# Queries and keys in 32 rows a head in plain fp32 instead of high and low parts

## The edit

Each head gets 32 columns in the staging tiles: 16 numbers and 16 zeros, in fp32. Four heads fill one transpose, so the queries of a sequence take four transposes instead of eight, the keys one instead of two, and each result leaves PSUM in half as many copies. The cuts in high and low parts are gone from VectorE, ScalarE and GpSimd. Head group g lies in rows 32g to 32g+31 of both transposed tiles, and a score is an fp32 product of these 32 rows. The scores of two groups are issued one behind the other, and then their two masks.

```diff
-        qst = sb("qst", [P, 2, 2, HEADS, 4 * HD], F32R)
-        kst = sb("kst", [P, 2, 2, KVH, 4 * HD], F32R)
+        qst = sb("qst", [P, 2, 2, HEADS * HP])
+        kst = sb("kst", [P, 2, 2, KVH * HP])
-        kpad = sb("kpad", [P, 2, KVH, P], F32R)
-        qT = sb("qT", [P, 2, 2, REP * P], F32R)
+        kT = sb("kT", [P, 2, P])
+        qT = sb("qT", [P, 2, REP * P])
...
-                    q_hi, q_lo, _ = q_stage(p % 2)
-                    pool.wait_ge(q_high_ready, p + 1)
-                    nc.gpsimd.tensor_tensor(q_lo, q_n, q_hi[:, :, 0].bitcast(F32),
-                                            ALU.subtract).then_inc(q_low_ready, 1)
...
             def q_transposes(p, a):
-                for pr in range(2):
-                    m = 4 * p + 2 * a + pr
-                    if pr == 0:
-                        pe.wait_ge(q_low_ready, p + 1)
-                        pe.wait_ge(q_blanks_ready, 2)
-                    if m >= 2:
-                        pe.wait_ge(q_copied, m - 1)
-                    for j in range(REP):
-                        two = qst[:, p % 2, a, 4 * j + 2 * pr:4 * j + 2 * pr + 2, :].rearrange("p s c -> p (s c)")
-                        last = nc.tensor.transpose(ps[:, Q_BANK + pr, j * P:(j + 1) * P], two.bitcast(F32), ident)
-                    last.then_inc(q_transposed, 1)
+                pe.wait_ge(staged, STAGE_STEPS * (p + 1))
+                pe.wait_ge(blanks_ready, 2)
+                if p >= 1:
+                    pe.wait_ge(q_copied, 2 * (p - 1) + a + 1)
+                for j in range(REP):
+                    last = nc.tensor.transpose(ps[:, Q_BANK + a, j * P:(j + 1) * P],
+                                               qst[:, p % 2, a, j * P:(j + 1) * P], ident)
+                last.then_inc(q_transposed, 1)
...
             def scores(p, a, groups):
                 for g in groups:
...
-                    o = bank(S_BANK + g % 2)
-                    nc.tensor.matmul(o, kpad[:, a, g, :], qT[:, a, g // 2, :], start=True, stop=False)
-
-                    nc.tensor.matmul(o, cb[:, B_ID:B_ID + P], cb[:, B_MASK:B_MASK + REP * P],
+                    r = slice(HP * g, HP * g + HP)
+                    nc.tensor.matmul(bank(S_BANK + g % 2), kT[r, a, :], qT[r, a, :], start=True, stop=False)
+                for g in groups:
+                    nc.tensor.matmul(bank(S_BANK + g % 2), cb[:, B_ID:B_ID + P], cb[:, B_MASK:B_MASK + REP * P],
                                      start=False, stop=True).then_inc(scores_ready, 1)
...
             def q_copies(p, a):
-                for pr in range(2):
-                    m = 4 * p + 2 * a + pr
-                    act.wait_ge(q_transposed, m + 1)
-                    if p >= 1:
-                        act.wait_ge(scores_ready, 8 * (p - 1) + 4 * a + 2 * pr + 2)
-                    copy(qT[:, a, pr, :], bank(Q_BANK + pr), q_copied)
+                act.wait_ge(q_transposed, 2 * p + a + 1)
+                if p >= 1:
+                    act.wait_ge(scores_ready, 8 * (p - 1) + 4 * a + 4)
+                copy(qT[:, a, :], bank(Q_BANK + a), q_copied)
...
-                copy(kp[0:64, :, :, 0, :], kT[0:64], k_copied)
-                copy(kp[64:128, :, :, 1, :], kT[64:128], k_copied)
+                copy(kT.rearrange("p a t -> p (a t)"), bank(V_BANK)[:, 0:2 * P], k_copied)
...
-            def high_queries(p):
-                act.wait_ge(staged, STAGE_STEPS * p + 2)
-                if p >= 2:
-                    act.wait_ge(q_transposed, 4 * (p - 1))
-                copy(q_stage(p % 2)[0], bc(q_n, 2, 2), q_high_ready)
...
             def stage(p):
...
-                V.tensor_copy(kv[:, :, 0], k).then_inc(staged, 1)
-                dve.wait_ge(staged, base + 3)
-                V.tensor_tensor(kv[:, :, 1], k, kv[:, :, 0].bitcast(F32), ALU.subtract).then_inc(staged, 1)
+                V.tensor_tensor(k_rows[:, b, :, :, 0:HD], heads(qcos[:])[:, :, HEADS:],
+                                rn_v[:, :, HEADS:], ALU.mult).then_inc(staged, 1)
+                if p >= 2:
+                    dve.wait_ge(q_transposed, 2 * (p - 1))
+                V.tensor_tensor(q_rows[:, b, :, :, 0:HD], heads(qcos[:])[:, :, 0:HEADS],
+                                rn_v[:, :, 0:HEADS], ALU.mult).then_inc(staged, 1)
```

More of the change, by code:

```diff
@@ L35 @@
 PADV = 160
-LN_STEPS, NORM_STEPS, ROPE_STEPS, STAGE_STEPS = 14, 6, 3, 4
+LN_STEPS, NORM_STEPS, ROPE_STEPS, STAGE_STEPS = 14, 6, 3, 2
+HP = 32
 ROUTE_STEPS, CHOSEN_STEPS, TABLE_STEPS = 9, 2, 12
@@ L180, in attention_moe_program @@
         words_added, segments_added = sems("words_added", SEQS), sems("segments_added", SEQS)
-        half_ready, kpad_vz_ready = sem("half_ready"), sem("kpad_vz_ready")
-        filled, q_blanks_ready = sem("filled"), sem("q_blanks_ready")
+        half_ready, vz_ready = sem("half_ready"), sem("vz_ready")
+        filled, blanks_ready = sem("filled"), sem("blanks_ready")
         attn_weights_cut = sem("attn_weights_cut")
@@ L193, in attention_moe_program @@
         rotation_steps, rope_added, staged = sem("rotation_steps"), sem("rope_added"), sem("staged")
-        q_high_ready, q_low_ready = sem("q_high_ready"), sem("q_low_ready")
         k_transposed, k_copied = sem("k_transposed"), sem("k_copied")
@@ L251, in attention_moe_program @@
         vz_v = vz.rearrange("p b a (g c) -> p b a g c", c=PADV)
[L252 to L259, removed]
+        q_rows = qst.rearrange("p b a (s c) -> p b a s c", c=HP)
+        k_rows = kst.rearrange("p b a (g c) -> p b a g c", c=HP)
         raw_f = raw.rearrange("p k e d -> p (k e d)")
@@ L395, in _ @@
             embedding_power(0, 14)
-            nc.gpsimd.memset(kpad[:].bitcast(F32), 0.0).then_inc(kpad_vz_ready, 1)
             embedding_power(1, 5)
@@ L404, in _ @@
             pool.wait_ge(filled, 4)
-            nc.gpsimd.memset(vz_v[:, :, :, :, HD:HD + 1], 1.0).then_inc(kpad_vz_ready, 1)
+            nc.gpsimd.memset(vz_v[:, :, :, :, HD:HD + 1], 1.0).then_inc(vz_ready, 1)
             for t in range(4, 6):
@@ L425, in _ @@
                     embedding_power(i + 2, 14)
-                if live(i + 1):
-                    p = i + 1
-                    q_hi, q_lo, _ = q_stage(p % 2)
-                    pool.wait_ge(q_high_ready, p + 1)
-                    nc.gpsimd.tensor_tensor(q_lo, q_n, q_hi[:, :, 0].bitcast(F32),
-                                            ALU.subtract).then_inc(q_low_ready, 1)
                 for t in later:
@@ L500, in k_transposes @@
                 for a in range(2):
-                    for pr in range(2):
-                        c = (2 * a + pr) * P
-                        keys = kst[:, p % 2, a, 2 * pr:2 * pr + 2, :].rearrange("p g c -> p (g c)").bitcast(F32)
-                        last = nc.tensor.transpose(ps[:, V_BANK, c:c + P], keys, ident)
+                    last = nc.tensor.transpose(ps[:, V_BANK, a * P:(a + 1) * P], kst[:, p % 2, a, :], ident)
                 last.then_inc(k_transposed, 1)
@@ L511, in scores @@
                     if g == 0:
-                        pe.wait_ge(k_copied, 2 * (p + 1))
+                        pe.wait_ge(k_copied, p + 1)
                         pe.wait_ge(constants_in, 16 * 6)
-                    pe.wait_ge(q_copied, 4 * p + 2 * a + g // 2 + 1)
+                        pe.wait_ge(q_copied, 2 * p + a + 1)
                     if m >= 2:
                         pe.wait_ge(probs_ready, m - 1)
-                    o = bank(S_BANK + g % 2)
-                    nc.tensor.matmul(o, kpad[:, a, g, :], qT[:, a, g // 2, :], start=True, stop=False)
-                    nc.tensor.matmul(o, cb[:, B_ID:B_ID + P], cb[:, B_MASK:B_MASK + REP * P],
+                    r = slice(HP * g, HP * g + HP)
+                    nc.tensor.matmul(bank(S_BANK + g % 2), kT[r, a, :], qT[r, a, :], start=True, stop=False)
+                for g in groups:
+                    nc.tensor.matmul(bank(S_BANK + g % 2), cb[:, B_ID:B_ID + P], cb[:, B_MASK:B_MASK + REP * P],
                                      start=False, stop=True).then_inc(scores_ready, 1)
@@ L525, in values @@
                 if groups[0] == 0 and a == 0:
-                    pe.wait_ge(k_copied, 2 * (p + 1))
+                    pe.wait_ge(k_copied, p + 1)
                     pe.wait_ge(values_ready, p + 1)
-                    pe.wait_ge(kpad_vz_ready, 2)
+                    pe.wait_ge(vz_ready, 1)
                 if groups[0] == 0 and a == 1:
@@ L560, in output_transposes @@
                     if a == 0:
-                        pe.wait_ge(q_copied, 4 * p + 6 if live(p + 1) else 4 * p + 4)
+                        pe.wait_ge(q_copied, 2 * p + 3 if live(p + 1) else 2 * p + 2)
                     for j in range(REP):
@@ L785, in keys @@
                 act.wait_ge(k_transposed, p + 1)
-                if p == 0:
-                    act.wait_ge(kpad_vz_ready, 2)
-                else:
+                if p >= 1:
                     act.wait_ge(scores_ready, 8 * p)
```

(24 more changed lines are left out.)

## What the kernel has to compute

```python
q = q / (norm(q) + EPS);  k = k / (norm(k) + EPS)      # 16 query heads, 4 key heads, 16 wide
q = q * cos + rotate_half(q) * sin                      # k likewise
scores = einsum('bhqd,bhkd->bhqk', q, repeat(k, 4)) / sqrt(16)
scores = where(mask, scores, -inf)                      # mask: cols <= rows
y = einsum('bhqk,bhkd->bhqd', softmax(scores), repeat(v, 4))
```

## The kernel as it stood

| | |
|---|---|
| median of 3 runs | 355.15 us (354.84 to 357.3) |
| profiled execution, span | 357.0 us |
| TensorE busy | 254.3 us (71%), 1474 products |
| VectorE busy | 239.0 us (67%) |
| ScalarE busy | 137.0 us (38%) |
| GpSimd busy | 168.5 us (47%) |
| chain that ended last, by engine | PE 32%, DVE 22%, DMA 14%, POOL 13%, issue 11%, ACT 4% |

### Profiler output for the unedited kernel

The page is one execution under the profiler, slowest core; times in us unless marked ns, Lnnn a source line. Parts: engine busy times, 40 slices in busy tenths (PEclk is TensorE's granted clock), DMA queues, the critical chain, the costliest instruction groups (busy, mean ns, idle before and its releaser), DMA issues.

```text
span 357.0 us, 5950 instructions
## 1 busy us (share of the span) xinstructions
PE 254.3 (71%) x1474; PEld 191.7 (54%) x1474; DVE 239.0 (67%) x774; ACT 137.0 (38%) x279; POOL 168.5 (47%) x154
## 2 busy tenths in 40 slices
PE   0015686899989899898999985109899699799100
PEld 0005542647646475474866554108899599799000
DVE  1357547594987979879595257746688098578285
ACT  1002355467665656556576441003333133233000
POOL 3768546454668587653515041730355145435300
PEclk9999889899999999999999999557999699899755
DMA  7454158222212248120101044452345144432397
GB/s 213 68 103 132 16 142 240 47 30 32 30 18 72 29 101 255 15 76 0 60 0 46 15 133 163 142 140 51 109 137 135 47 124 103 132 91 87 94 340 279
DMA packets 30654, 36.13 MB, mean 101 GB/s; under 512 B 3999, under 2 KB 28321, under 8 KB 30369
## 3 DMA queue, kind: packets, MB, share of 16 engines
q1 hardware_dynamic: 17968, 18.94, 18.3%
q0 software_dynamic: 8016, 12.63, 15.0%
q10 hardware_dynamic: 4640, 4.21, 3.6%
HBM read 23.26 MB, written 13.42 MB: 103 GB/s over the span
## 4 chain that ended last, share of the span: by engine, by line
PE 32%; DVE 22%; DMA 14%; POOL 13%; issue 11%; ACT 4%; DVEq 1%; SPq 1%; POOLq 0%; ACTq 0%
PE ps L468 7%; POOL x_rows L444 6%; PE ps L533 6%; PE ps L470 6%; PE ps L469 6%; POOL h L357 4%; DMA raw<-y_rows 3%; DMA vz<-x_rows 3%; DMA h<-w_word,widx 3%; DMA h<-w_seg,sidx 3%; PE ps L681 2%; PE ps L702 2%; DVE h L1309 2%; DVE bn L951 1%; POOL qst L431 1%
## 5 line engine op out<-in xcount | busy, mean ns | idle before, releaser
L533 PE MATMUL ps<-prob,vz 128*128 128x512 f32 x128 | 64.5, 624 | 5.9 <-ACT prob L765 5.8
L450 POOL DMA_INDIRECT y_rows<-yd,to_row x39 | 38.2, 980 | 59.9 <-DVE yd L1298 50.9
L444 POOL DMA_INDIRECT x_rows<-rows,dest x32 | 35.3, 1102 | 29.6 <-DVE dest L1133 21.1
L743 ACT ACTIVATE xT_hi<-ps 128x256 fp32r<-128x256 f32 (+1 forms) x47 | 19.8, 421 | 76.3 <-PE ps L681 46.9
L533 PEld LDWEIGHTS ps<-prob,vz 128*128 128x128 f32 x128 | 23.4, 199 | 25.7 <-ACT prob L765 13.1
L765 ACT ACTIVATE prob<-ps 128x512 f32<-128x512 f32 x64 | 34.8, 598 | 3.6 <-PE ps L520 3.6
L518 PE MATMUL ps<-qT,kpad 128*128 128x512 f32 x64 | 31.9, 552 | 3.3 <-ACT kpad L743 2.3
L468 PE MATMUL ps<-w_hi,xT_hi 128*128 x78 | 26.8, 343 | 7.1 <-issue 5.4
L357 POOL DMA_INDIRECT h<-w_word,widx x16 | 25.5, 1594 | 9.0 <-DMA h<-w_pos 5.5
L357 POOL DMA_INDIRECT h<-w_seg,sidx x16 | 25.2, 1575 | 4.9 <-issue 2.8
L1277 DVE TENSOR_TENSOR y<-ps,prob 128x256 f32<-128x256 f32 x39 | 16.3, 418 | 16.6 <-issue 14.2
(11 more groups left out here) (141 smaller groups left out, 701.9 us busy)
## 6 DMA issues: line engine op xcount, KB each, us to landing
vz<-x_rows SPq DMA_DIRECT2D x39, 129.0 KB, 2.3
raw<-w SPq DMA_DIRECT2D x4, 1024.0 KB, 7.6
raw<-y_rows SPq DMA_DIRECT2D x16, 256.0 KB, 5.6
prob<-b SPq DMA_DIRECT2D x2, 1024.0 KB, 7.3
out<-h ACTq DMA_DIRECT2D x8, 256.0 KB, 5.3
h<-w_pos SPq DMA_DIRECT2D x3, 512.0 KB, 3.8
x_rows<-pad_rows ACTq DMA_DIRECT2D x1, 903.0 KB, 5.4
y_rows<-yd,to_row POOLq DMA_INDIRECT x39, 3.1
```

The costliest lines, as they stand in the source:

```text
L444: nc.gpsimd.indirect_dma_start(out=x_rows, out_offset=bass.IndirectOffsetOnAxis(ap=dest[:, t, k:k + 1], axis=0), in_=rows[:, t % (2 * RBUF ...
L450: nc.gpsimd.indirect_dma_start(out=y_rows, out_offset=bass.IndirectOffsetOnAxis(ap=to_row[:, t:t + 1], axis=0), in_=slot_y[:, n, :], in_of ...
L533: ins = nc.tensor.matmul(bank(V_BANK), vz[:, p % 2, a, g * P:(g + 1) * P], prob[:, a, g, :], start=(g == 0), stop=(g == KVH - 1))
L743: nc.scalar.activation(out_ap, in_ap, ACT.Copy).then_inc(done, 1)
```

## Timing with the edit

Run time went up by 1.2%.

The changed kernel takes 360.49 us (median of 4 runs, 359.37 to 363.16), beside 355.0 us for the kernel before. The ratio is 1.0125, with a 95% interval of 1.0086 to 1.0165: slower by 1.25%.

A forecast was written before the change was run, and what follows sets the result against it. The prediction took TensorE as nearly the bound, busy 20.03 of 21.6 us a pair. Over eight pairs its middle case summed +17 - 8 - 2.5 = +6 us; it predicted 362 us, range 350 to 378.

The forecast's parts named there:

- 3.2 us for the scores: TensorE, pair loop: eight fp32 scores a pair, neighbours half overlapping, add 3.2 us a pair.
- 1.1 for the transposes: TensorE, pair loop: ten of 20 fp32 transposes removed, worth 1.1 us a pair.
- 1 for idle time: Pair loop: ScalarE's copy and GpSimd's low part leave the chain, returning about 1 us of TensorE's idle time a pair.
- the 2.5 us that the forecast took off once for the start: Before the first scores: the shorter chain off TensorE returns 2.5 us once.
- overlap by half: TensorE scores, middle case: second half of one overlaps first half of the next; two take 1.29 us instead of 0.50.
- its rival of 348 us: Two scores overlap wholly, +1.4 us a pair, and the shorter chain sets the pair: 348 us; faster by over 1% 0.22.
- push up a little: TensorE: switches between products of 32 and 128 rows have no measured row and add a little, size not given.

## Looking back

### Why the prediction was right, and which of its terms were not

The forecast was 362 us (350 to 378), slower by more than 1% with a chance of 0.61, against 355 before. It came out at 360.5 us, a ratio of 1.0125. The total was right, and partly by luck, since several of its terms were off and cancelled. For a pair the forecast added 3.2 us for the scores and took off 1.1 for the transposes and 1 for idle time, +1.1 us; what the traces give is +2.6, -0.44 and -1.57, which is +0.6, and the pairs did grow by 0.65 us on average. Eight pairs then gave less than forecast, and the 2.5 us that the forecast took off once for the start did not show at the first values.

**The main cause.** The score product in fp32 instead of fp32r costs 18 us, and that is more than everything else in the change gives back. With nothing but the two transposed tiles set to fp32r the changed kernel took 342.2 us, 0.9615 of the kernel before. All else in the change is thus worth 3.9% in the other direction, about 14 us. TensorE, which had 1.6 us of idle time in a pair of 21.6 us, became the chain: 65% of the last chain instead of 32%, and 22.3 us a pair with 0.7 us idle.

**The price of the scores: the size about right, the mechanism wrong.** The forecast had two fp32 scores of separate rows overlap by half, 1.29 us, and put whole overlap into its rival of 348 us. The overlap is whole. Two scores of 32 rows take 1.06 us to their masks, and one alone, with its mask right behind it, took 1.05 us. What was left without a price (the forecast said that switches of rows "push up a little") is the visit to products of 32 rows: 0.29 us each time (1.37 us for a score with its mask, where two records of 128 rows and a mask take 0.86 + 0.22 us). The visit comes four times a pair, so about 9 us in the whole loop. With it two scores and their masks take 1.60 us (1.50 us from their start, and 0.10 us more than usual between the product before and the first score) instead of 1.01. The last two scores of a pair take 1.73 us from their start, because the second of them must wait for ScalarE's exponential in its bank and so begins later than the first. Together that is 3 x 0.59 + 0.82 = 2.6 us a pair, where the forecast had 3.2. The Trainium skill ("TensorE: Matmul & The Clock Gate", Part 3) says that products in different row groups run concurrently, which the 1.06 us for two beside 1.05 us for one confirm. The Trainium skill ("TensorEngine Tiling (Array Packing)", Key Properties) says that a change of the tiling mode drains TensorE. The 0.10 us before the first record of a visit and the 0.09 us behind the last fit that; a third of the 0.29 us, however, lies between the two records of one score, 0.53 us apart instead of 0.43, with no change of rows between them. What the visit costs is measured, its cause stays open.

**The transposes: over-priced.** The forecast counted ten transposes fewer a pair at 0.11 us each, 1.1 us. Each does take that long, but six of the ten stood before a wait of TensorE for VectorE's low part of the projection's input, and their time turned into 0.71 us of idle time. Only four were on the path, 0.44 us a pair. Issued twice, so that TensorE made as many as before, they cost 2.6 us (363.4 us in all; the intervals touch, so the size is loose), a pair went from 22.3 to 22.7 us, and the wait shrank to 0.15 us.

**The shorter chain: its worth depends on who sets the pace.** The forecast let the removal of ScalarE's copy and GpSimd's subtraction return 1 us of TensorE's idle time a pair. That idle time went from 1.57 to 0.71 us, and the 0.71 are the new wait behind the transposes, so all of the old 1.57 us is gone (0.97 for an exponential of ScalarE and 0.50 for VectorE in the pair read). Not all of it is the chain's doing. Put back in the changed kernel the two operations cost 4 us (365.4 us), half a microsecond a pair; put back where the scores are fp32r and TensorE has room, they cost 12 us (354.9 against 342.2 us). So the chain was worth 12 us with room on TensorE, and with the fuller TensorE 4. The rest of the vanished idle time was filled by the longer scores themselves; this is read from the difference, not from a run of its own. The kernel before had been paced by this ring of three engines as much as by TensorE, although TensorE was busy for 93% of the pair.

**The start: right, and given back in the profiled execution.** The forecast took off 2.5 us once, before the first scores. The first score begins at 43.12 us instead of 45.43, 2.3 us earlier, and the rotation of the second pair's queries at 47.90 instead of 51.70. But TensorE had the low clock in the second two scores. The windows view of the kernel after, and its timeline for the second two scores:

```profile
45.00:50.00 5.00, 4.74 (x8) 2.03 (x9) 4.30 (x13) 2.90 (x8) 2.97 (x3) 0.54 0.65 215
...
45.26 2.56 PE L498 MATMUL ps<-qT,kT 32*128 32x512 f32 x4 [0.47 <-ACT prob L742]
```

At a granted clock of 0.54 (0.72 in the same stretch of the kernel before) these two scores took 2.56 us instead of 1.13, and the first values start at 48.6 us in both kernels. TensorE had been idle for 0.74 and 0.47 us before the first and the second two scores. The fall is not shown to belong to the change: with each transpose issued twice, the granted clock was 1.00 from 45 to 50 us and the first values started at 47.5 us. In the six pairs that follow, from rotation to rotation, a pair takes 22.15 us on average instead of 21.50, which eats the 3.8 us of the earlier rotation. The rest of the loss comes at the end of the loop, where the other engines have little left to do and TensorE alone sets the time: the last values start at 212.3 us instead of 208.8.

### What to carry to other kernels

Price a removed instruction by what stands behind it on its own engine: transposes before a wait were worth nothing, the same transposes before ready work were worth their full time. Where two engines' chains both come close to the period, a gain on one is paid out only while the other has room: the same two operations were worth 12 us with a light TensorE and 4 us with a full one. Small products in separate rows need a neighbour and a long stay: two together cost no more than one, but each visit to 32-row products cost 0.29 us, so a full-size product placed between two of them loses both the overlap and a second visit.

### What the runs showed of the hardware

- One fp32 product of 32 rows over 512 columns is not shorter than one of 128 rows but longer: 1.05 us to the next product, beside 0.86 us, and 0.53 us between its own two records, beside 0.43. Two in separate rows take 1.06 us. The Trainium skill ("TensorE: Matmul & The Clock Gate", Why this matters for your kernels) says that one product of K=32 (a sum over 32 rows) takes the same time as one of K=128; among its full-size neighbours here it took 0.19 us more.
- The low clock came to a TensorE that was idle for only 0.16 us between 139.5 and 147.0 us. With single 32-row products between masks the granted clock was 1.00 from 139.5 to 142.0 us, 0.76 from 143.0 to 144.8 and 0.50 from 144.8 to 147.0, and 0.91 on average from 100 to 200 us. Before the fall it had run single scores of 32 rows, each followed by a mask, and the gate's products of 8 columns. With both masks behind two scores it was 1.00 from 70 to 200 us, with 32-row products side by side as well as with 128-row ones. The kernel with single 32-row products took 413 us, of which some 37 us are the extra time of the products at full clock. What in these products brings the clock down no run here tells.
